# A vision-transformer block: fewer, larger loads in another order, seven PSUM banks instead of five, and a new order of work on every engine

### What does this kernel compute?

```python
h = concat([cls_tok, patches @ W.T + b])          # patches: 768 numbers each
n = layernorm(h)
q, k, v = split(n @ W_proj.T, 3)
h = h + n + softmax(q @ k.T + causal_mask) @ v
n = layernorm(h)
# bitlinear(x, w, g): rmsnorm(x) * g, rounded to 8 bits by its row's largest value,
# times w rounded to -1, 0, 1 by the mean of |w| over the whole matrix
up, gate = split(bitlinear(n, w_in, g_in), 2)     # w_in: 1024 x 192
h = h + bitlinear(silu(gate) * up, w_out, g_out)  # w_out: 192 x 512
```

### Which lines change?

- The embedding is done in two parts of three chunks instead of three of two, so the first tile's patches and the token weight come in two pieces each; `Ec` goes, and `Eb` takes its bias rows.
- SyncE's list of loads has another order: all patches, `w_qk`, `w_v` and the mask before `w_out`, and `w_in` (768 KB) after that.
- PSUM banks 5 and 6 are used as well, and nearly all waits between the calls of TensorE's list go.
- The lists of all engines have a new order. VectorE's `xr` (unused) and `yr` go; ScalarE does `yr` for the last tile too. The splitting of the bias rows becomes a function `rowp`, called first as before.

```diff
-EMBED_PARTS = 3
+EMBED_PARTS = 2
...
-        in_embed = [psum[b] for b in (0, 0, 3, 0, 3)]
-        in_a = [psum[b] for b in (1,)]
-        in_xT = [psum[b] for b in (1, 1, 0, 1, 4)]
-        in_gT = [psum[b] for b in (1, 0, 0, 1, 4)]
-        in_v = [psum[b] for b in (2, 1, 0, 1, 0)]
-        in_score = [psum[b] for b in (4, 4, 3, 1, 3)]
-        in_pT = [psum[b] for b in (0, 0, 3, 1, 3)]
-        in_pv = [psum[b] for b in (1, 0, 0, 1, 0)]
-        in_q1T = [psum[b] for b in (4, 2, 1, 2, 3)]
-        in_gate = [psum[b] for b in (2, 3, 1, 2, 3)]
-        in_up = [psum[b] for b in (4, 0, 4, 0, 4)]
-        in_q2T = [psum[b] for b in (3, 4, 0, 2, 1)]
-        in_out = [psum[b] for b in (3, 4, 3, 2, 1)]
-        in_wsum = [psum[b] for b in (4, 1)]
+        in_embed = [psum[b] for b in (0, 1, 2, 5, 2)]
+        in_a = [psum[b] for b in (3,)]
+        in_xT = [psum[b] for b in (4, 1, 5, 6, 6)]
+        in_gT = [psum[b] for b in (6, 0, 5, 3, 0)]
+        in_v = [psum[b] for b in (0, 0, 3, 6, 4)]
+        in_score = [psum[b] for b in (4, 4, 1, 5, 1)]
+        in_pT = [psum[b] for b in (6, 2, 2, 4, 1)]
+        in_pv = [psum[b] for b in (3, 4, 0, 5, 5)]
+        in_q1T = [psum[b] for b in (2, 3, 4, 0, 5)]
+        in_gate = [psum[b] for b in (6, 2, 1, 2, 4)]
+        in_up = [psum[b] for b in (0, 3, 6, 3, 1)]
+        in_q2T = [psum[b] for b in (0, 6, 5, 3, 4)]
+        in_out = [psum[b] for b in (2, 1, 0, 6, 2)]
+        in_wsum = [psum[b] for b in (3, 1)]
...
             for p in range(EMBED_PARTS):
                 part = slice(PART_CH * p, PART_CH * (p + 1))
                 sp.dma_start(patch_sb[:, 0, part], patches[:, 0, part]).then_inc(s_patch0[p], 16)
                 sp.dma_start(wtok_sb[:, part], w_tok[:, part]).then_inc(s_wtok[p], 16)
-                if p == EMBED_PARTS - 2:
-                    sp.dma_start(token_sb[:], token_rows).then_inc(s_token, 16)
+            sp.dma_start(token_sb[:], token_rows).then_inc(s_token, 16)
+            sp.dma_start(patch_sb[:, 1], patches[:, 1]).then_inc(s_patch[1], 16)
             sp.dma_start(wqk_sb[:], w_qk).then_inc(s_wqk, 16)
-            sp.dma_start(patch_sb[:, 1], patches[:, 1]).then_inc(s_patch[1], 16)
+            sp.dma_start(patch_sb[:, 2], patches[:, 2]).then_inc(s_patch[2], 16)
             sp.dma_start(wv_sb[:], w_v).then_inc(s_wv, 16)
+            sp.dma_start(mask_sb[:], mask).then_inc(s_mask, 16)
+            sp.dma_start(patch_sb[:, 3], patches[:, 3]).then_inc(s_patch[3], 16)
+            sp.dma_start(patch_sb[:, 4, :, 0:SIZE[4]], patches[:, 4, :, 0:SIZE[4]]).then_inc(s_patch[4], 16)
+            sp.dma_start(wout_f[:], w_out).then_inc(s_wout, 16)
             sp.dma_start(win_f[:], w_in).then_inc(s_win, 16)
-            sp.dma_start(mask_sb[:], mask).then_inc(s_mask, 16)
-            sp.dma_start(patch_sb[:, 2], patches[:, 2]).then_inc(s_patch[2], 16)
-            sp.dma_start(wout_f[:], w_out).then_inc(s_wout, 16)
-            for t in range(3, TILES):
-                sp.dma_start(patch_sb[:, t, :, 0:SIZE[t]], patches[:, t, :, 0:SIZE[t]]).then_inc(s_patch[t], 16)
-
             sp.dma_start(gin_sb[:], g_in.partition_broadcast(P)).then_inc(s_gin, 16)
             sp.dma_start(gout_sb[:], g_out.partition_broadcast(P)).then_inc(s_gout, 16)
...
         def _(pool):
...
-            pow1(0); hx(0); wround(0); pow1(1); hx(1); pow1(2); wround(1); pow1(3); hx(2); hx(3); pow2(0)
-            pow1(4); hx(4); pow2(1); pow2(2); pow2(3); pow2(4); yg(0); yg(1); pow3(0); yg(2); yg(3)
-            pow3(1); pow3(2); pow3(3); pow3(4)
+            pow1(0); hx(0); pow1(1); hx(1); pow1(2); hx(2); wround(0); pow1(3); hx(3); pow1(4); wround(1)
+            pow2(0); hx(4); pow2(1); pow2(2); pow2(3); yg(0); pow2(4); pow3(0); yg(1); pow3(1); yg(2); yg(3)
+            pow3(2); pow3(3); pow3(4)
...
         def _(act):
...
-            hc(0); acopy(0); xTc(0); wabs_(0); vc(0); hc(1); gTc(0); wabs_(1); prb(0); hc(2); hc(3); xTc(1)
-            pTc(0); vc(1); gTc(1); hc(4); xTc(2); xTc(3); prb(1); gTc(2); gTc(3); xr(0); xTc(4); pTc(1)
-            prb(2); prb(3); gTc(4); pTc(2); pTc(3); vc(2); xr(1); prb(4); vc(3); tab(0); pTc(4); vc(4)
-            q1c(0); q1c(1); xr(2); silu(0); xr(3); silu(1); q1c(2); q1c(3); sq(0); xr(4); silu(2); silu(3)
-            q1c(4); sq(1); sq(2); silu(4); yr(0); sq(3); sq(4); q2c(0); yr(1); yr(2); yr(3); q2c(1); q2c(2)
-            q2c(3); q2c(4)
+            hc(0); acopy(0); hc(1); xTc(0); hc(2); wabs_(0); vc(0); gTc(0); hc(3); xTc(1); prb(0); wabs_(1)
+            pTc(0); gTc(1); xTc(2); hc(4); xTc(3); prb(1); vc(1); gTc(2); pTc(1); gTc(3); xTc(4); prb(2); gTc(4)
+            xr(0); pTc(2); prb(3); vc(2); vc(3); xr(1); pTc(3); prb(4); q1c(0); tab(0); q1c(1); vc(4); pTc(4)
+            silu(0); xr(2); silu(1); sq(0); q1c(2); sq(1); xr(3); silu(2); q1c(3); xr(4); sq(2); q1c(4); silu(3)
+            yr(0); silu(4); sq(3); yr(1); q2c(0); sq(4); q2c(1); yr(2); yr(3); yr(4); q2c(2); q2c(3); q2c(4)
...
         def _(dve):
...
-            st1f(0); ag1(0); ve1f(0); xn(0); st1f(1); wsc(0); ag1(1); wiv(0); wdq(0); ve1f(1); nmx(0)
-            wsc(1); rin(0); wdq(1); st1f(2); wclip(0); xn(1); ag1(2); wqn(0); ve1f(2); st1f(3); wiv(1)
-            ag1(3); ve1f(3); xn(2); wclip(1); xn(3); wqn(1); h2(0); st2f(0); ag2(0); st1f(4); ve2f(0)
-            xg(0); ag1(4); nmx(1); ve1f(4); xmx(0); rx(0); sp1(0); rin(1); alpha(0); xn(4); ka(0); k1f(0)
-            c2(0); nmx(2); nmx(3); rin(2); h2(1); rin(3); st2f(1); ag2(1); ve2f(1); xg(1); xmx(1); rx(1)
-            sp1(1); k1f(1); alpha(1); nmx(4); ka(1); c2(1); rin(4); h2(2); st2f(2); ag2(2); h2(3); xg(2)
-            st2f(3); xmx(2); ag2(3); ve2f(2); rx(2); xg(3); ve2f(3); xmx(3); k1f(2); h2(4); rx(3); sp1(2)
-            st2f(4); k1f(3); alpha(2); ag2(4); sp1(3); ka(2); ve2f(4); xg(4); y(0); xmx(4); c2(2); alpha(3)
-            sp1(4); rx(4); ka(3); alpha(4); k1f(4); c2(3); ka(4); y(1); c2(4); ms(0); ymx(0); y(2); ry(0)
-            ymx(1); ms(1); k2f(0); y(3); ry(1); ms(2); y(4); ymx(2); ms(3); ymx(3); k2f(1); ry(2); ry(3)
-            ms(4); k2f(2); yg(4); k2f(3); sp2(0); ymx(4); sp2(1); sp2(2); ry(4); sp2(3); sp2(4); k2f(4)
-            al2f(0); al2f(1); yr(4); al2f(2); al2f(3); al2f(4); fin(0); fin(1); fin(2); fin(3); fin(4)
+            def rowp(_):
...
+            rowp(0); st1f(0); ag1(0); ve1f(0); xn(0); st1f(1); ag1(1); ve1f(1); st1f(2); ag1(2); ve1f(2); xn(1)
+            xn(2); wsc(0); st1f(3); wiv(0); nmx(0); ag1(3); ve1f(3); rin(0); wdq(0); wclip(0); xn(3); h2(0)
+            st1f(4); wsc(1); st2f(0); wiv(1); ag1(4); ag2(0); nmx(1); ve2f(0); xg(0); ve1f(4); wqn(0); wdq(1)
+            xmx(0); xn(4); rx(0); wclip(1); nmx(2); rin(1); h2(1); sp1(0); k1f(0); st2f(1); alpha(0); rin(2)
+            ag2(1); ve2f(1); nmx(3); xg(1); xmx(1); sp1(1); rx(1); alpha(1); ka(0); ka(1); c2(0); k1f(1); rin(3)
+            nmx(4); c2(1); wqn(1); h2(2); st2f(2); rin(4); h2(3); ag2(2); st2f(3); xg(2); ve2f(2); ag2(3)
+            xmx(2); xg(3); rx(2); ve2f(3); k1f(2); sp1(2); xmx(3); alpha(2); y(0); h2(4); y(1); st2f(4); rx(3)
+            ag2(4); k1f(3); ve2f(4); xg(4); ms(0); sp1(3); xmx(4); ka(2); alpha(3); rx(4); ka(3); k1f(4); y(2)
+            c2(2); ms(1); ymx(0); sp1(4); ry(0); alpha(4); c2(3); k2f(0); ka(4); ymx(1); y(3); ry(1); ms(2)
+            k2f(1); ymx(2); y(4); ry(2); ms(3); ymx(3); k2f(2); c2(4); ry(3); yg(4); k2f(3); ms(4); ymx(4)
+            sp2(0); ry(4); sp2(1); k2f(4); sp2(2); al2f(0); al2f(1); sp2(3); sp2(4); al2f(2); fin(0); al2f(3)
+            al2f(4); fin(1); fin(2); fin(3); fin(4)
...
         def _(pe):
...
             def T3(t):
                 n = SIZE[t]
-                if t < YR_DVE:
-                    pe.wait_ge(yr_ready, t + 1)
-                else:
-                    pe.wait_ge(yr_dve_ready, t - YR_DVE + 1)
+                pe.wait_ge(yr_ready, t + 1)
...
-            Ea(0); Eb(0); Ec(0); A(0)
-            pe.wait_ge(h_ready, 1)
-            Ea(1); Eb(1)
-            pe.wait_ge(a_ready, 1)
-            T1(0); Ec(1); GT(0); V(0); Ea(2); wsm(0); Eb(2)
-            pe.wait_ge(wscale_ready, 1)
-            S(0); Ec(2)
-            pe.wait_ge(gT_ready, 1)
-            wsm(1)
-            pe.wait_ge(h_ready, 2)
-            Ea(3); Eb(3); Ec(3)
-            pe.wait_ge(h_ready, 3)
-            Ea(4)
-            pe.wait_ge(wscale_ready, 2)
-            T1(1)
-            pe.wait_ge(h_ready, 4)
-            PT(0); Eb(4); V(1)
-            pe.wait_ge(pT_ready, 1)
-            GT(1)
-            pe.wait_ge(v_ready, 2)
-            PV(0); Ec(4)
-            pe.wait_ge(gT_ready, 2)
-            T1(2)
-            pe.wait_ge(h2_ready, 1)
-            T1(3)
-            pe.wait_ge(prob_ready, 1)
-            S(1); GT(2); GT(3)
-            pe.wait_ge(gT_ready, 3)
-            PT(1)
-            pe.wait_ge(prob_ready, 2)
-            T1(4)
-            pe.wait_ge(h_ready, 5)
-            S(2)
-            pe.wait_ge(gT_ready, 4)
-            S(3)
-            pe.wait_ge(pT_ready, 2)
```

(69 more changed lines are left out.)

### What does the profiler show before the change?

One profiled execution on the slowest core, in us unless ns is written; L12 is line 12 of the kernel. 1 busy time (PEld: TensorE's weight loads), 2 busy tenths in 40 slices (PEclk: granted clock), 3 DMA queues, 4 the chain that ended last, 5 costly groups with the idle time before them and its releaser, 6 DMA issues.

```text
span 57.1 us, 1019 instructions
## 1 busy us (share of the span) xinstructions
PE 47.3 (83%) x308; PEld 38.1 (67%) x308; DVE 35.0 (61%) x149; ACT 30.1 (53%) x78; POOL 22.5 (39%) x36
## 2 busy tenths in 40 slices
PE   2999909899659999999999999999776878589700
PEld 1768708699449999997999998864323447267500
DVE  1000082420005399799945796999999999999720
ACT  5300002212499502346566659938949989899200
POOL 4700000340001996994840040053765959950000
PEclk9999999999999999999999999999999999999999
DMA  0689989999999100000000000000000000000262
GB/s 0 174 224 279 230 241 283 272 225 224 379 375 332 64 0 0 11 0 0 0 6 0 0 0 0 0 11 0 0 0 6 0 0 0 0 0 0 67 187 71
DMA packets 3714, 5.23 MB, mean 92 GB/s; under 512 B 1099, under 2 KB 2877, under 8 KB 3613
## 3 DMA queue, kind: packets, MB, share of 16 engines
q1 hardware_dynamic: 3709, 5.17, 32.2%
HBM read 4.71 MB, written 0.45 MB: 90 GB/s over the span
## 4 chain that ended last, share of the span: by engine, by line
PE 38%; DMA 17%; DVE 17%; SPq 9%; POOL 5%; issue 5%; ACT 1%; DVEq 1%
DMA patch_sb<-patches_dram 17%; PE psum L739 11%; PE psum L783 6%; PE psum L806 5%; DVE y_sb L605 4%; PE psum L859 4%; PE psum L793 3%; POOL yg_sb L337 2%; SPq L273 2%; POOL rinv L329 2%; DVE alpha L543 2%; SPq L272 2%; PE psum L772 2%; PE psum L824 2%; DVE st L522 2%
## 5 line engine op out<-in xcount | busy, mean ns | idle before, releaser
L739 PE MATMUL psum<-wtok_sb,patch_sb 128*128 128x192 f32 (+1 forms) x60 | 13.0, 357 | 2.6 <-DMA wtok_sb<-w_tok_dram 1.4
L739 PEld LDWEIGHTS psum<-wtok_sb,patch_sb 128*128 128x128 f32 (+1 forms) x60 | 10.4, 200 | 3.9 <-DMA patch_sb<-patches_dram 3.0
L885 PE MATMUL psum<-warm_sb 128*128 128x256 bf16 x39 | 6.9, 337 | 1.0 <-DVE warm_sb L700 1.0
L370 ACT ACTIVATE h_sb<-psum 128x192 f32<-128x192 f32 (+1 forms) x5 | 1.6, 324 | 10.3 <-PE psum L754 10.3
L315 POOL TENSOR_TENSOR rstd<-ve,expo 128x1 f32<-128x1 f32 (+1 forms) x5 | 3.6, 728 | 8.4 <-DVE ve L490 8.3
L329 POOL TENSOR_TENSOR rinv<-ve,expo 128x1 f32<-128x1 f32 (+1 forms) x5 | 3.2, 651 | 9.4 <-DVE ve L533 9.4
L885 PEld LDWEIGHTS psum<-warm_sb 128*128 128x128 bf16 x39 | 4.6, 119 | 2.6 <-DVE warm_sb L700 1.0
L337 POOL TENSOR_TENSOR yg_sb<-y_sb,gout_sb 128x512 f32<-128x512 f32 x4 | 5.1, 1276 | 2.2 <-DVE y_sb L605 2.2
L480 DVE BATCH_NORM_STATS2 st<-h_sb 128x6 f32<-128x192 f32 (+1 forms) x5 | 1.7, 348 | 6.7 <-ACT h_sb L370 6.7
L783 PE MATMUL psum<-xT_sb,a_sb 96*96 96x128 f32 (+1 forms) x40 | 4.8, 268 | 0.0
L783 PEld LDWEIGHTS psum<-xT_sb,a_sb 96*96 96x96 f32 x40 | 4.5, 163 | 0.1
(11 more groups left out here) (99 smaller groups left out, 108.8 us busy)
## 6 DMA issues: line engine op xcount, KB each, us to landing
patch_sb<-patches_dram SPq DMA_DIRECT2D x3, 384.0 KB, 9.9
win_f<-w_in_dram SPq DMA_DIRECT2D x1, 768.0 KB, 9.8
wtok_sb<-w_tok_dram SPq DMA_DIRECT2D x3, 192.0 KB, 3.6
patch_sb<-patches_dram SPq DMA_DIRECT2D x3, 128.0 KB, 2.7
wout_f<-w_out_dram SPq DMA_DIRECT2D x1, 384.0 KB, 10.1
out_dram<-out_sb SPq DMA_DIRECT2D x2, 192.0 KB, 2.3
wqk_sb<-w_qk_dram SPq DMA_DIRECT2D x1, 288.0 KB, 5.6
gout_sb<-g_out_dram SPq DMA_DIRECT2D x1, 256.0 KB, 8.0
```

Source lines behind the costliest of these rows:

```text
L739: nc.tensor.matmul(in_embed[t][0:n, 0:D], patch_sb[:, t, k, 0:n], wtok_sb[:, k, :], start=(k == 0), stop=False)
L885: nc.tensor.matmul(in_warm[:, 0:2 * P], warm_sb[:, 0:P], warm_sb[:], start=True, stop=True)
```

### What were the times without the change?

| What | Value |
| --- | --- |
| time, median of 3 runs | 59.15 us (58.73 to 59.25) |
| span of the profiled execution | 57.1 us |
| TensorE (PE) busy | 47.3 us, 83% |
| VectorE (DVE) busy | 35.0 us, 61% |
| ScalarE (ACT) busy | 30.1 us, 53% |
| GpSimd (POOL) busy | 22.5 us, 39% |
| read from memory, written | 4.71 MB, 0.45 MB |

### Faster or slower?

New time over old: 1.041, so slower.

The changed kernel takes 61.82 us (median of 4 runs, 61.24 to 62.98); the kernel before took 58.94 us beside it (58.43 to 59.25). The ratio is 1.041 (95% interval 1.031 to 1.051): slower by 4%. Runs in the chip's slower state are left out of that ratio, so it rests on the 61.24 and 61.37 us runs; the profile is of the latter.

What follows compares the result with a forecast made beforehand. TensorE, almost gapless from 16.35 us to 37.90 us, then VectorE, nine tenths busy from near 36 to 54 us, were taken to bound it. Gains 0.5 and 0.3, loss 0.3: 0.5 off 59.15, likeliest 58.6 us, range 57.2 to 60.3.

Steps and rivals of the forecast that it cites:

- The step that said TensorE is even at 16.35 us: TensorE's embedding: about 2.9 us idle for tile 1's patches offsets earlier loads, leaving its sum even at 16.35 us.
- The step that gave the late weight 0.3 us: Input weight, loaded last near 18 us: ScalarE's pass ends near 20.2 us, holding back tile 0's copies; 0.3 us lost.
- The step that gave the new order 0.5 us: Attention of tile 1 about 1.2 us earlier, tiles 2 and 3 about 0.5; VectorE's dense stretch starts some 0.5 us sooner.
- The step that took the last tile's rounding off VectorE for 0.3 us: Last tile's rounding moves from VectorE to ScalarE: 0.3 us gained, estimated as half of a two-input pass of 0.67 us.
- the 1.09 us wait: TensorE's wait for tile 2's patches before; predicted to go, as they land about 4 us earlier, near 12.5 us.
- the slower outcome named in one sentence: Idle lowers TensorE's clock or ScalarE's hold reaches later tiles: about 60.5 us; slower by over 1% had chance 0.31.

### Why was the forecast wrong?

**The main cause.** The forecast was 58.6 us, slightly faster, and the kernel took 61.82 us. TensorE takes one sum over the whole input weight of the feed-forward part, from which the rounding scale of that weight comes. The forecast had TensorE ask for it near 20.2 us; it started at 22.55 us, because two things were late at once: TensorE itself, after a wait for tile 1's patches and a stretch at half clock, and ScalarE's pass over that weight, which is now loaded last. From this sum on the new order is one rigid train: 37.0 us from the start of the sum to the end, in the changed kernel and in six variants of it that moved the sum between 21.47 and 23.36 us. The first 15.1 us of the train are TensorE's own list, which runs without idle time up to the first feed-forward matmul; then the chain that ends last passes to ScalarE and, from 43.7 us on, to VectorE. To keep the old span of 57.1 us the sum would have to start at 57.1 - 37.0 = 20.1 us, and 22.55 - 20.1 = 2.45 us is the 2.5 us by which the span grew. Even the forecast's 20.2 us would have given 57.2 us by this train, level with the kernel before and not 0.5 us faster (an estimate from these numbers). So of the 3.0 us between forecast and result, 2.35 us are the late sum and about 0.6 us the order of the work behind it.

**Two gates closed at the same moment.** TensorE came to the sum at 22.5 us through its own delay, and ScalarE's pass over the late weight ended at 22.49 us. That is why neither repair alone told much. With the clock held by 32 matmuls on zeros, put into the wait for tile 1's patches, TensorE was there at 19.8 us, waited 2.36 us for the weight and began at 22.18 us. With the weight loaded early and the clock left to fall, the pass ended at 21.85 us and TensorE came at 23.05 us. With both repaired, the next gate was tile 3's patches, which the weight had pushed back in the queue: 21.59 us, and 60.43 us of time. With 16 such matmuls and the weight ahead of tile 4's patches the kernel was level with the one before, 1.002 (0.996 to 1.009); with 32 and the weight there it was not, 1.016 (1.006 to 1.025). In the profiles of these two the weight landed at 19.1 and at 20.1 us, and TensorE waited 1.18 us for it in the second; the runs behind both ratios left no profile, so it is not shown that the landing makes their difference.

**The step that said TensorE is even at 16.35 us.** It counted the idle time for tile 1's patches (2.9 us; it measured 3.78) and left the clock at its upper level, with the fall named only as a way in which it could come out slower. The clock fell: half speed from 8 to 15 us, and the remaining embedding of tiles 0 and 1 took 5.82 us where it takes 3.13 us with the clock held. These 2.7 us are what brought TensorE to the sum at 22.5 us; with the clock held it was there at 19.8 us. The cause of the wait was rightly seen, that tile 1's first half stands ahead of tile 0's second: with tile 0's second half alone put back to its old place, the longest wait before the sum over the weight fell to 1.76 us and the clock held up to the sum. The Trainium skill, in "TensorE: Matmul & The Clock Gate", section "What's actually happening", says that the slow clock is the default state and that activity releases it; the trace agrees, with 1.00 granted over 32 filling matmuls and 0.50 where they were missing.

**The step that gave the late weight 0.3 us.** It had the weight land near 18 us and ScalarE's pass end at 20.2 us. It landed at 20.4 us and the pass ended at 22.49. The size that failed is the rate: 230 to 280 GB/s was carried over from the earlier slices, but the last slices before the landing moved 201, 177 and 167 GB/s. The mechanism, ScalarE held while TensorE asks for the sum, was right; with the clock held, the wait for it measured 2.36 us.

**The step that gave the new order 0.5 us.** The attention of tile 1 was to come 1.2 us earlier with TensorE even, and VectorE's dense stretch, and the end with it, 0.5 us sooner. The first part is not refuted: tile 1's product with the values starts 9.1 us after the sum in all seven profiles of the train, so with the sum at 20.2 us it would start near 29.3 us, an estimate, against 30.77 us before. What failed is that the end follows. Timeline of TensorE in the kernel before:

```profile
17.16 0.38 PE L879 MATMUL psum<-wabs,ones_sb 96*128 96x1 f32 x2
...
30.77 0.49 PE L823 MATMUL psum<-v_sb,pT_sb 128*128 128x192 f32 x2
...
39.62 0.38 PE L831 MATMUL psum<-ident,xr_sb 128*96 128x128 f32 x2
```

Up to the last of these rows, the third tile's feed-forward transposes, TensorE has run the same work in both orders (228 matmul records each). From there to the end the old order took 57.1 - 39.62 = 17.5 us; the new one took 18.8 us in the changed kernel, in the one with the weight ahead of tile 4's patches and in the one with both gates eased (32 filling matmuls, the weight in its old place). So of the 2.5 us, 1.2 us are TensorE's delay up to that point (40.84 against 39.62) and 1.3 us are the order of the work behind it. Most of the 1.3 us can be followed on VectorE: from that point to the start of the last tile's maximum it took 10.77 us before and 11.54 us in the changed kernel, busy for all but 0.07 us of either, since it had done 20.04 us of its work when that stretch began, against 20.60 before. A further 0.44 us lie behind that maximum (next step). The traces point to an earlier stage for that. Between 20 and 28 us it was busy 7.49 us before, 4.41 us in the changed kernel and 4.51 us with both gates eased; there the rounding of the weight hangs on the sum and stands in VectorE's list ahead of other work, and with both gates eased VectorE idled 2.23 us for the sum and 0.84 us for GpSimd's rounding behind it. No run put parts of that order back one by one, so what the 1.3 us consist of is read from traces only.

**The step that took the last tile's rounding off VectorE for 0.3 us.** It brought nothing that the traces show. VectorE lost an instruction of 0.48 us, but two one-column instructions that stop behind GpSimd (last section) took 2.70 us together where two such took 2.18 before, and its busy time is 35.0 us in both kernels. The new rounding ended at 54.20 us, 0.8 us after its scale (53.28 us and 0.16 us long), on an engine that takes 0.72 us for it, ScalarE; and from the start of the last tile's maximum to the last result it now takes 4.58 us (52.38 to 56.96) against 4.14 us (50.39 to 54.53).

**What held.** Tile 2's patches did come in time, and the 1.09 us wait was gone; the slower outcome named in one sentence, by the fallen clock or by ScalarE's hold, at 60.5 us, is the one that came, by both at once, and 1.3 us above that price.

### What carries over to other kernels?

Before an order of work is judged, find the last point at which the engine with the gapless list can be held up, here TensorE's sum over a weight, and write down every chain that ends at it with its time; two chains that end together hide each other, and repairing either shows almost nothing. A wait costs more than its length if it lowers TensorE's clock for the work behind it, so an idle time longer than any in the profile at hand should also be priced with the work behind it at the half rate, here 2.7 us beside the 3.78 us of the wait. An engine that is nearly full to the end, here VectorE, gives back at the end what it could not do earlier: count what it has done by then, not only when its dense stretch starts. Putting the largest load last makes everything wait for the whole queue, and moving it up pushes back what was behind it: count both sides.

### What did the hardware show that was not expected?

The clock does not fall with the wait alone. After 3.78 us of idle time it was low from just after 8 us to 14.9 us; after 4.05 us, in the kernel with the weight ahead of tile 4's patches, it fell at about 10.5 us, when matmuls had already run for a microsecond, and only for 3.4 us. Waits of 1.18, 1.36 and 1.76 us left it up; waits of 2.36 and 2.56 us at the sum over the weight were followed by a fall. A wait of 1.2 us, which TensorE has in all nine forms of the new order between 45 and 51 us, ahead of the first feed-forward output transposes (`T3(0)`), was followed by a fall within 1 us in four profiles and by none that near in the other five. The same filling matmul took 222 ns in the first 17 (3.77 us) and, in the kernel with 16 filling matmuls, 119 ns in the sixteen behind the first embedding (1.91 us), though the profile gives a granted clock of 1.00 for both stretches.

Small VectorE instructions can stop behind GpSimd. Timelines of VectorE and of GpSimd in the changed kernel:

```profile
45.30 1.44 DVE L516 SCALAR_TENSOR_TENSOR alpha<-smax,wdeq 80x1 f32<-80x1 f32 x1
...
46.74 0.13 DVE L616 SCALAR_TENSOR_TENSOR k<-ymax_inv,rinv 128x1 f32<-128x1 f32 x1
...
48.24 1.26 DVE L616 SCALAR_TENSOR_TENSOR k<-ymax_inv,rinv 128x1 f32<-128x1 f32 x1
```

```profile
45.45 1.27 POOL L313 TENSOR_TENSOR yg_sb<-y_sb,gout_sb 128x512 f32<-128x512 f32 x1
...
48.21 1.28 POOL L313 TENSOR_TENSOR yg_sb<-y_sb,gout_sb 128x512 f32<-128x512 f32 x1 [1.48 <-DVE y_sb L572]
```

The instruction on a single column at L616 takes 0.13 us while GpSimd idles (46.72 to 48.21 us) and 1.26 us when a GpSimd multiplication of 512 columns runs. The one at 45.30 us takes 1.44 us, and it and the multiplication beside it end within 0.02 us of each other (46.74 and 46.72 us). The Trainium skill, in "SBUF — State Buffer", section "Who interferes with whom", says that a VectorE instruction with two inputs in SBUF contends with a GpSimd instruction that reads SBUF, and that the ports they share are an exclusive lock; the trace agrees, with 1.26 us against 0.13 us. Beside a GpSimd instruction of one column no stop is seen: at 43.23 us such a VectorE instruction took 0.15 us while GpSimd ran one from 43.16 to 43.73 us. The kernel before has two such stops in the same stretch, of 1.18 and 1.00 us, so a part of the longer end may lie here; no run isolated it.
